# A selective scan with a mixture of experts: lag of the sum over states, rings of C and decay, a wait of GpSimd, and 14 drives on ScalarE

## What was changed

Five constants change. The sum over states of a step is taken two steps behind the scan in place of three; the C ring has five slots in place of six, the decay ring five in place of four, and a decay tile is made four steps ahead in place of three. ScalarE makes the drives of steps 58 and 60 in place of 59, 14 in a unit in place of 13, so VectorE makes 42 in place of 43. And the product of GpSimd at the step in which VectorE runs the minimum waits until the minimum is done.

```diff
-DECAYS, AHEAD = 4, 3
+DECAYS, AHEAD = 5, 4
 RING = 4
-CRING = 6
-LAG = 3
+CRING = 5
+LAG = 2
 POOL_STEPS = (2, 6, 18, 22, 34, 38, 50, 55)
-ACT_STEPS = (9, 11, 13, 15, 25, 27, 29, 41, 43, 46, 59, 61, 63)
+ACT_STEPS = (9, 11, 13, 15, 25, 27, 29, 41, 43, 46, 58, 60, 61, 63)
...
                 def weigh(u, j, s):
 
+                    g = s // NS
                     pool.wait_ge(scan_done, s + 1)
                     pool.wait_ge(c_loaded[s % CRING], 16 * (s // CRING + 1))
+                    if j % NS == START[j // NS] + 7 and g + 1 < GROUPS:
+                        pool.wait_ge(soft_ready, g + 2)
                     nc.gpsimd.tensor_tensor(out=c_sb[:, s % CRING, :], in0=state[:, s % RING, :], in1=c_sb[:, s % CRING, :], op=ALU.mult).then_inc(hc_ready, 1)
```

## What the kernel has to compute

```python
delta = softplus(dt @ dtproj_w.T + dtproj_b)
A = -exp(A_log)
def step(h, inp):
    xt, dlt, bt, ct = inp
    h = exp(dlt[:, :, None] * A) * h + (dlt * xt)[:, :, None] * bt[:, None, :]
    return (h, einsum('bdn,bn->bd', h, ct))
_, ys = lax.scan(step, h0, xs)
```

## Where the time went without the edit

| | |
|---|---|
| time, median of 3 | 4224.02 us |
| profiled execution | 4223.78 us, span 4222.0 us |
| VectorE busy, share of the span | 3824.8 us, 91% |
| TensorE | 3474.2 us, 82% |
| GpSimd | 3242.2 us, 77% |
| ScalarE | 2706.2 us, 64% |
| in 130 to 3560 us: VectorE busy | 3324.66 of 3430 us |
| in 130 to 3560 us: GpSimd, TensorE, ScalarE busy | 3164.36, 2753.33, 2547.39 us |

### One profiled run, no edit

One profiled execution on the slowest core, in us unless ns is written; L12 is line 12 of the kernel. 1 busy time (PEld: TensorE's weight loads), 2 busy tenths in 40 slices (PEclk: granted clock), 3 DMA queues, 4 the chain that ended last, 5 costly groups with the idle time before them and its releaser, 6 DMA issues. The chain is left out here.

```text
span 4222.0 us, 52331 instructions
## 1 busy us (share of the span) xinstructions
PE 3474.2 (82%) x16896; PEld 2225.3 (53%) x16896; DVE 3824.8 (91%) x3339; ACT 2706.2 (64%) x4730; POOL 3242.2 (77%) x1485
## 2 busy tenths in 40 slices
PE   7888888888878888888788888877787668999998
PEld 3555555555555555555555555545455445555554
DVE  1999999999999999999999999999999985676766
ACT  4777777777777777777777777777777651111110
POOL 1999999999999999999999999999999980000000
PEclk9898999998999999989999899899989898999999
DMA  4565667665666666656566666665666553122110
GB/s 132 198 225 202 223 215 229 212 232 205 223 202 222 217 233 211 231 202 223 202 227 214 222 223 228 202 218 198 221 209 220 195 199 140 60 72 77 60 65 15
DMA packets 344931, 791.91 MB, mean 188 GB/s; under 512 B 32072, under 2 KB 159568, under 8 KB 340592
## 3 DMA queue, kind: packets, MB, share of 16 engines
q1 hardware_dynamic: 344688, 788.90, 55.5%
HBM read 711.20 MB, written 77.59 MB: 187 GB/s over the span
## 5 line engine op out<-in xcount | busy, mean ns | idle before, releaser
L1107 POOL TENSOR_TENSOR c_sb<-state,c_sb 128x1024 f32<-128x1024 f32 x1024 | 2445.5, 2410 | 185.0 <-DVE state L1024 181.5
L597 PEld LDWEIGHTS y_ps<-ident,c_sb 128*128 128x128 f32 x8192 | 1022.9, 151 | 477.2 <-issue 306.8
L841 ACT ACTIVATE decay<-delta,neg_a 128x1024 f32<-128x1024 f32 x896 | 1019.6, 1140 | 360.4 <-DVE state L1024 357.7
L597 PE MATMUL y_ps<-ident,c_sb 128*128 128x128 f32 x8192 | 1158.2, 290 | 59.9 <-POOL c_sb L1107 59.5
L1024 DVE TENSOR_TENSOR_SCAN state<-decay,carry,u_ps 128x1024 f32<-128x1024 f32 x448 | 1044.8, 2343 | 12.4
L1024 DVE TENSOR_TENSOR_SCAN state<-decay,u_ps 128x1024 f32<-128x1024 f32 x448 | 1018.1, 2283 | 13.3 <-ACT decay L841 1.3
L1002 DVE TENSOR_TENSOR u_ps<-dx,u_ps 128x1024 f32<-128x1024 f32 x688 | 831.8, 1209 | 21.9 <-PE u_ps L559 21.9
L559 PE MATMUL u_ps<-parts,row_sel 128*128 128x512 bf16 x1376 | 471.8, 429 | 327.1 <-DVE state L1024 294.0
L1299 POOL TENSOR_SCALAR rs<-mv 128x4 f32<-128x4 f32 x32 | 7.3, 228 | 695.6 <-DVE mv L1472 695.6
L831 ACT ACTIVATE dxs<-dxT,bT 128x128 f32<-128x128 f32 x1664 | 506.3, 388 | 0.0
L1370 PE MATMUL pE<-w_exp,x1T 128*128 128x512 f32 x1024 | 460.4, 598 | 28.5 <-DVE v L1556 28.5
(11 more groups left out here) (133 smaller groups left out, 4021.5 us busy)
## 6 DMA issues: line engine op xcount, KB each, us to landing
c_sb<-bc_rows SPq DMA_DIRECT2D x1024, 512.0 KB, 5.9
decay<-bc_rows SPq DMA_DIRECT2D x128, 512.0 KB, 3.9
win<-xi_all SPq DMA_DIRECT2D x24, 1030.0 KB, 8.1
xi_all<-io SPq DMA_DIRECT2D x64, 256.0 KB, 2.9
y_half<-ys SPq DMA_DIRECT2D x64, 256.0 KB, 7.5
z_all<-io SPq DMA_DIRECT2D x64, 256.0 KB, 4.9
y_fwd<-y_half SPq DMA_DIRECT2D x64, 256.0 KB, 6.2
y_all<-ys SPq DMA_DIRECT2D x64, 256.0 KB, 7.5
```

What stands on the lines that cost most here:

```text
L597: last = nc.tensor.matmul(y_ps[:, k * P:(k + 1) * P], c_sb[:, r % CRING, k * P:(k + 1) * P], ident[:, :], is_transpose=True, start=(n == 0 ...
L841: nc.scalar.activation(decay[:, s % DECAYS, :], delta[:, g % 2, :], ACT.Exp, scale=neg_a[:, unit_of(u)[2], m, n:n + 1]).then_inc(decay_rea ...
L1107: nc.gpsimd.tensor_tensor(out=c_sb[:, s % CRING, :], in0=state[:, s % RING, :], in1=c_sb[:, s % CRING, :], op=ALU.mult).then_inc(hc_ready, 1)
```

## On the chip

The edit cost 1.8% of the run time.

The kernel got slower: 4299.89 us (median of four runs, 4287.48 to 4312.55) against 4223.99 us, a ratio of 1.0181 with an interval of 1.0153 to 1.0208. The forecast was 4172 us.

The account below looks back on a forecast made before the run. VectorE was taken to bound the scan stage, busy 3324.66 of 3430 us. From 4224 us, 19 for the drives and 43 for the minimum were subtracted and 10 for waits added, giving 4172 us, range 4150 to 4205.

Parts of the forecast that it names:

- VectorE bounds the scan stage, and a microsecond taken from its queue is one of the end: Scan stage, 130 to 3560 us: VectorE is busy 3324.66 of 3430 us, so time taken from its queue shortens the kernel.
- The minimum's wait, 43 us won: Minimum at L993, slowed by GpSimd's products: holding the second product back wins 43 of 56 us of excess.
- One more ScalarE drive per unit, 19 us won: Scan stage: one more ScalarE drive in each of 16 units removes 16 VectorE multiplications of 1209 ns, 19 us.
- 10 us given back by a busier GpSimd and ScalarE: Scan stage: GpSimd's later product and ScalarE's drives crowded at steps 58 to 63 return some 10 us as VectorE waits.
- The C ring with five slots and lag two asks for a slot at the same step as six with lag three, so I count nothing: C ring in the scan stage: slots are asked for at an unchanged step, so no gain or loss was counted.
- The strongest way to the other side: Scan stage: TensorE stands at the sum and spreads B late, 1 us in six steps per unit, costing 96 us: 4258 us.
- A chance of 8 in 100 for a slower kernel: Whole kernel: 0.08 for slower by over 0.2%, against 0.87 for faster by over 0.2% and 0.05 for within 0.2%.
- The fifth decay slot: Decay ring in the scan stage: each producer's condition stays unchanged with one step more of lead; counted as nothing.

## Afterwards

### Why the prediction was wrong

The change made the kernel 76 us slower, 4299.89 us against 4223.99. The main cause is the lag of two between the scan and the sum over states, which the prediction counted at nothing: with the lag alone put back to three the kernel took 4213.68 us, and with the lag of two alone in the kernel before it took 4280.96 us. The second cause is where VectorE's code of the experts' loop came to lie: 30 us.

**"VectorE bounds the scan stage, and a microsecond taken from its queue is one of the end": right only while its own waits stay the same.** The engine's work shrank by 57.1 us, but its gaps grew by 100.5 us, and the stage ended 43.2 us later.

**The minimum's wait, 43 us won: right in kind, a little too high.** With GpSimd's wait for the minimum alone in the kernel before, the time fell by 38.8 us (4183.67 us against 4222.49), and the minimum fell from 131.8 to 93.5 us. The estimate that GpSimd would lose by it did not come true: the same collision had also stretched its products, by 45.6 us in all.

**One more ScalarE drive per unit, 19 us won: right for the scan stage, wrong for the kernel.** With the 14 drives alone in the kernel before, that stage was 36.8 us shorter: 19.3 us by fewer multiplications and most of the rest by a shorter minimum (111.3 us in place of 131.8), which the prediction did not see. But the kernel took 4221.39 us against 4222.49. In the experts' stage behind it the same code took 783.3 us in place of 753.0. VectorE's stream is 16 instructions shorter, so the loop of that stage lies elsewhere in it; in five of the loop's passes of two chunks VectorE stood at the head of the loop with nothing shown that it waited for, and 145 packets of instructions were fetched in place of 119. Sixteen one-column memsets ahead of it, doing no work, brought the stage to 754.6 us in the kernel with wait and drives and the old lag and rings, where it took 779.6 us without them. The prediction took the experts' stage as fixed without saying so.

**10 us given back by a busier GpSimd and ScalarE: not seen.** With wait and drives together, and lag and rings as before, VectorE's gaps rose by 1.0 us, from 22.9 to 23.9. The scan stage was 54.6 us shorter, and the three terms gave 52 (19 + 43 - 10); that they come so close is luck, since in this kernel the minimum gave 37.3 us in place of 43 and the 10 us did not come. With the memsets that kernel took 4169.59 us: the forecast of 4172 us was the time of a kernel without the new lag and with the old code placement.

**"The C ring with five slots and lag two asks for a slot at the same step as six with lag three, so I count nothing": this is the step that failed.** It looked at the lag from the side of the ring, where it frees a slot, and took that for all of it. On TensorE the lag is a deadline: at its step s it must take the product of step s-2 before it comes to spread B or turn the drive for s+1. (So the code has it in most steps of a group; from the group's step 2 on, where ScalarE still fetches the last group's sum, it is one step more, until TensorE catches up in step 6 or 7.) A product takes 2.37 us and GpSimd often starts it late, after a drive, dx or a link of the softplus of the same length; with lag three a late product was asked for a step later and did no harm (59.5 us of waits), with lag two TensorE waited 445.7 us. One link further VectorE waited for it, at step 0 of a unit for 1.2 to 2.1 us with the full clock and for up to 3.81 us where TensorE's granted clock fell too. The strongest way to the other side named just this mechanism, TensorE standing at the sum and spreading B late, and priced it at 96 us. In the kernel with wait and drives the lag cost 86.2 us by itself (4213.68 to 4299.89) and 99.6 us with its rings (4200.32 to 4299.89). So mechanism and size were there; what failed is that the sum left them out. A chance of 8 in 100 for a slower kernel was low for what the rows showed: TensorE already waiting 59.5 us at a lag of three, and GpSimd with only 177.8 us of idle time before its products in 3430 us. The time given with it, 4258 us, left out the 10 us of the sum and knew nothing of the experts' 30 us.

**The gains don't add.** The lag alone cost only 58 us beside the kernel before, though it opened the same gaps of VectorE (122.4 us). The waits let GpSimd catch up, and the minimum shortened itself to 81.6 us. The three parts (wait, drives, lag) all reach for the same 50 us of the minimum. With wait and drives in place it stood at 94.5 us already, 104.0 with the new rings, and the lag could take only 11.0 or 20.5 us more from it (83.5 us after the change).

**The fifth decay slot** was not run by itself. Together with five C slots at lag three it made the kernel 13 us slower than the old rings (4213.68 against 4200.32), and what rose there was GpSimd's wait for C loads, from 1.4 to 15.0 us. Whether it does anything by itself stays open, and so does what the five C slots cost at lag two.

### What to carry to other kernels

A lag between a producer and an engine that works in order is slack for everything queued behind the consumer; before it is shortened to free a buffer, compare when the product is ready, on the busiest stretch and not on the mean, with when the consumer will now ask for it. When a part of a change shortens an instruction stream, look at the time of every later stage in the trace: a loop that was not touched can move by 30 us. And price parts of a change both alone and together, since two of them may win the same time.

### What the runs showed of the hardware

A collision of VectorE and GpSimd was waited out in this trace and not shared. At 2024.84 us of the trace before, the minimum (two SBUF operands, 1.20 us when undisturbed) met a product of GpSimd that had 0.5 us to go, and waited through the next one as well: 3.89 us, while the two products took an undisturbed 4.68 us. The Trainium skill (SBUF — State Buffer, section "SBUF: two separate sides") says that a VectorE instruction with two SBUF inputs and a GpSimd one that reads SBUF take a shared pair of ports as a lock: the one that starts first has it for its whole length, and the other is blocked. The trace agrees with the lock: in 47 of the 63 cases the minimum went first, and the product behind it took 3.2 to 3.4 us in place of 2.37. It does not agree with the order: in the other 16 the second product, though it started 0.4 us or more after the minimum, got in ahead of it, and the minimum ended 1.1 us after that product.

The place of a loop in an engine's instruction stream has a price. Most passes of the experts' loop (two chunks) took 87.6 us before and 93 to 96 us after the change, with 26 more packets of instructions over the run and pauses of up to 2.0 us at the loop's head. The Trainium skill (Runtime: NRT & Kernel Launch, section "Instruction fetch mechanics") says that instructions come in blocks ahead of time, and that a taken branch to one outside the two blocks held must wait for a fetch. The packets and the run with the memsets agree with that; at what placements it happens was not measured.

While TensorE waited in the experts' stage its granted clock was lower too: 0.95 from 3515 us to the end after the change, 0.97 from 3471 us before. The kernels with and without the sixteen memsets both show 0.96 in that stage and still differ by 25.0 us there, while TensorE's own busy time differs by 5.5 us (693.5 against 688.0), so that the clock by itself is not what made it longer.
